# A graph layer's first stage: x in 1 MB pieces into eight slots, weight products and edge tables made between the groups

### What is the reference?

```python
h = relu(layernorm(x))                                   # per row
hb = (h - mean(h, 0)) * rsqrt(var(h, 0) + eps) * gamma + beta   # over all 50000 rows
a_in  = segment_sum((hb @ W_in  + b_in )[src] * iw, dst)
a_out = segment_sum((hb @ W_out + b_out)[dst] * ow, src)
xi = concat(a_in, a_out) @ W_x2i + b_x2i                 # 50000 x 512
hh = hb @ W_h2h
gate, new = sigmoid(xi_i + hh_i), tanh(xi_n + hh_n)
out = x + new + gate * (hb - new)
```

### What was edited?

x is read for the first stage in 48 doubles of 1 MB (a partition's 8 rows of two groups are adjacent), then the last full group and the rest. Eight group slots hold them: xs and the upper part of pres. The third stage uses the same assignment of rows to groups, so its pieces are the halves of such pairs. Products and tables use two PSUM banks between groups 3 and 16; the turned h has three slots of two banks instead of four. The small transfers are issued by ACT, the matrices by SP, the clears begin once the matrices have landed and go three ahead, and gathers 4 to 6 are issued behind the last clears. The first stage's loop is written out.

```diff
+    def by_group(a):
+        pairs = a[0:2 * DOUBLES * GROUP, :].rearrange("(g p h r) f -> p g h (r f)", p=P, h=2, r=ROWS)
...
+    x_doubles = x[0:2 * DOUBLES * GROUP, :].rearrange("(g p r) f -> g p (r f)", p=P, r=2 * ROWS)
...
-    CLEARS_AHEAD = 2
+    CLEARS_AHEAD = 3
...
-        hT_ps1 = [[bank[2 * s + c] for c in range(KC)] for s in range(SLOTS)]
+        hT_ps1 = [[bank[2 * s + c] for c in range(KC)] for s in range(T_SLOTS)]
+        prep_ps = bank[2 * T_SLOTS:2 * T_SLOTS + 2]
...
+        AT_EDGES, AT_TABLES, AT_WT, AT_M = 3, 7, 8, (10, 11, 13, 14)
...
 def _(sp):
-            over_groups(sp, load1)
+            def load1(k):
+                before(sp, h_ready, 2 * k + 1, X_SLOTS)
+                sp.dma_start(x1_double[k % SLOTS], x_doubles[k]).then_inc(x_in[k % SLOTS], 16)
+            for k in range(SLOTS // 2):
+                load1(k)
+            sp.dma_start(Wmsg[:, IN], W_in.rearrange("(c p) n -> p c n", p=P)).then_inc(matrices_in, 16)
...
+            for k in range(SLOTS // 2, DOUBLES):
+                load1(k)
...
 def _(pool):
+            pool.wait_ge(matrices_in, 5 * 16)
+            for k in range(CLEARS_AHEAD):
+                pool.dma_start(pre_by_p[:, k * CLEAR * H2:(k + 1) * CLEAR * H2], zeros).then_inc(pre_cleared[k], 16)
+            def clears(first, last):
+                with pool.Fori(first, last) as i:
+                    for k in range(CLEARS_AHEAD):
+                        pool.wait_ge(pre_cleared[k], i * 16)
+                        pool.dma_start(pre_by_p[:, bass.ds((i * CLEARS_AHEAD + k) * (CLEAR * H2), CLEAR * H2)],
+                                       zeros).then_inc(pre_cleared[k], 16)
+            clears(1, 8)
...
             pool.wait_ge(edge_tables, 1)
-            for t in range(GATHERS_AHEAD):
+            pool.wait_ge(M_ready, 2 * KC)
+            for t in range(SLOTS):
+                for d in range(2):
+                    gather(t, d)
+            clears(8, CLEARS // CLEARS_AHEAD)
...
+            for t in range(SLOTS, GATHERS_AHEAD):
                 for d in range(2):
                     gather(t, d)
...
 def _(act):
-            act.wait_ge(pads_set, 1)
-            act.wait_ge(M_ready, 2 * KC)
+            act.wait_ge(pads_set, 2)
+            for a, rows in ((dst, edge_rows_i[:, 0]), (src, edge_rows_i[:, 1]),
+                            (w_in_edge, edge_rows[:, 2]), (w_out_edge, edge_rows[:, 3])):
+                act.dma_start(rows[:, 0, :], a[0:P * P].rearrange("(t e) -> t e", e=P)).then_inc(edges_in, 16)
...
+            def save_products(group):
+                if group == AT_WT + 2:
...
+                        nc.scalar.copy(WmsgT[:, d], prep_ps[d].rearrange("p (c n) -> p c n", c=KC)).then_inc(WT_saved, 1)
+                for k, at in enumerate(AT_M):
+                    if group == at + 2:
+                        act.wait_ge(M_ready, k + 1)
+                        nc.scalar.copy(M[:, k // KC, k % KC, :], prep_ps[k % 2]).then_inc(M_saved, 1)
...
 def _(pe):
-            pe.wait_ge(edge_tables, 1)
-            pe.wait_ge(M_saved, 2 * KC)
-            def nodes1(group, turn, b):
+            def nodes1(group, b):
                 n_p, n_r = size(group)
                 pe.wait_ge(h_ready, group + 1)
-                before(pe, hT_used, group, SLOTS)
+                before(pe, hT_used, group, T_SLOTS)
...
+                if group == AT_EDGES:
+                    turn_edges()
+                if group == AT_WT:
+                    turn_weights()
```

More of the change, by code:

```diff
@@ L66, in build @@
     BODIES = FULL // SLOTS
+    X_SLOTS = 2 * SLOTS
+    DOUBLES = FULL // 2
+    T_SLOTS = 3
+    assert FULL == 2 * DOUBLES + 1 and SLOTS % 2 == 0
     assert 0 < REST and REST % (16 * REST_ROWS) == 0 and FULL - BODIES * SLOTS == 1 and KC == 2 and H2 == 2 * D
@@ L84, in build, with rows_of @@
     pre_by_p = pre.rearrange("(p r) f -> p (r f)", p=P)
[L86 to L91, removed]
+    def by_group(a):
+        pairs = a[0:2 * DOUBLES * GROUP, :].rearrange("(g p h r) f -> p g h (r f)", p=P, h=2, r=ROWS)
+        last = a[2 * DOUBLES * GROUP:FULL * GROUP, :].rearrange("(p r) f -> p (r f)", r=ROWS)
+        rest = a[FULL * GROUP:N, :].rearrange("(p r) f -> p (r f)", r=REST_ROWS)
+        return pairs, last, rest
+    x_groups, out_groups, pre_groups = by_group(x), by_group(out), by_group(pre)
+    x_doubles = x[0:2 * DOUBLES * GROUP, :].rearrange("(g p r) f -> g p (r f)", p=P, r=2 * ROWS)
+    def rows_of(groups, group, turn, b):
+        pairs, last, rest = groups
+        if isinstance(group, int) and group >= 2 * DOUBLES:
+            return last if group == FULL - 1 else rest
+        return pairs[:, bass.ds(turn * (SLOTS // 2) + b // 2, 1), b % 2, :].rearrange("p a f -> p (a f)")
     ctx = ExitStack()
@@ L187, in build @@
         GATHERED = NEW - 2 * SLOTS * D
-        assert CLEAR * H2 <= GATHERED
+        assert CLEAR * H2 <= GATHERED and 2 * 2 * KC * D <= NEW - GATHERED and 2 * SLOTS * H2 == SLOTS * ROWS * D
+        Wmsg, WmsgT = [pres_flat[:, GATHERED + k * 2 * KC * D:GATHERED + (k + 1) * 2 * KC * D].rearrange("p (d c n) -> p d c n", d=2, c=KC)
+                       for k in range(2)]
+        x1 = [xs[:, b] for b in range(SLOTS)] + [
+            pres_flat[:, NEW + b * ROWS * D:NEW + (b + 1) * ROWS * D].rearrange("p (r f) -> p r f", r=ROWS) for b in range(SLOTS)]
+        x1_double = [xs[:, 2 * k:2 * k + 2].rearrange("p b r f -> p (b r f)") for k in range(SLOTS // 2)] + [
+            pres_flat[:, NEW + k * 2 * ROWS * D:NEW + (k + 1) * 2 * ROWS * D] for k in range(SLOTS // 2)]
         xg = [[pres_flat[:, GATHERED + (d * SLOTS + b) * D:GATHERED + (d * SLOTS + b + 1) * D] for b in range(SLOTS)] for d in range(2)]
@@ L215, in sems @@
             return [sem(name) for name in names.split()]
[L218 removed]
+        pool_const, pool_self, pads_set, edges_in, weights_in, matrices_in = sems("pool_const pool_self pads_set edges_in weights_in matrices_in")
         dve_self, rows_ready, edgeT_ready, edge_tables = sems("dve_self rows_ready edgeT_ready edge_tables")
@@ L258, in size, with over_groups @@
             return (REST_P, REST_ROWS) if isinstance(group, int) and group == GROUPS - 1 else (P, ROWS)
[L260 to L268, removed]
+        def over_groups(step):
+            for group in range(GROUPS):
+                step(group, group % SLOTS)
+        AT_EDGES, AT_TABLES, AT_WT, AT_M = 3, 7, 8, (10, 11, 13, 14)
         def over_groups3(engine, step):
@@ new lines, in _ @@
+            for k in range(SLOTS // 2):
+                load1(k)
+            sp.dma_start(Wmsg[:, IN], W_in.rearrange("(c p) n -> p c n", p=P)).then_inc(matrices_in, 16)
+            sp.dma_start(Wmsg[:, OUT], W_out.rearrange("(c p) n -> p c n", p=P)).then_inc(matrices_in, 16)
+            for d in range(2):
+                sp.dma_start(Wx[:, d], W_x2i[d * D:(d + 1) * D, :].rearrange("(c p) n -> p c n", p=P)).then_inc(matrices_in, 16)
+            sp.dma_start(Wh[:], W_h2h.rearrange("(c p) n -> p c n", p=P)).then_inc(matrices_in, 16)
@@ L364, in _, with load3 @@
+            for k in range(SLOTS // 2, DOUBLES):
+                load1(k)
+            sp.wait_ge(h_ready, 2 * DOUBLES - X_SLOTS + 2)
+            sp.dma_start(flat(x1[0]), x_groups[1]).then_inc(x_in[0], 16)
+            sp.dma_start(flat(x1[1][0:REST_P, 0:REST_ROWS]), x_groups[2]).then_inc(x_in[0], 16)
             sp.wait_ge(h_ready, GROUPS)
             sp.wait_ge(spare_used, 1)
-            def load3(what, group, b):
+            def load3(what, group, turn, b):
                 n_p, n_r = size(group)
[L369 to L373, removed]
+                rows, groups, loaded = (xs, x_groups, x3_in) if what == "x" else (pres, pre_groups, pre_in)
+                sp.dma_start(flat(rows[0:n_p, b, 0:n_r]), rows_of(groups, group, turn, b)).then_inc(loaded[b], 16)
@@ L375, in store3 @@
             def store3(group, turn, b):
                 n_p, n_r = size(group)
[L377 to L381, removed]
+                sp.dma_start(rows_of(out_groups, group, turn, b), flat(results[b % 2][0:n_p, 0:n_r])).then_inc(out_stored[b % 2], 16)
@@ L386, in nodes3 @@
                 if following:
-                    load3("x", group + SLOTS, b)
+                    load3("x", group + SLOTS, turn + 1, b)
                 store3(group, turn, b)
                 if following:
-                    load3("pre", group + SLOTS, b)
+                    load3("pre", group + SLOTS, turn + 1, b)
             for group in range(SLOTS):
-                load3("x", group, group)
+                load3("x", group, 0, group)
             for d in range(2):
@@ L395, in _ @@
             for group in range(SLOTS):
-                load3("pre", group, group)
+                load3("pre", group, 0, group)
             over_groups3(sp, nodes3)
@@ L403, in _ @@
         def _(pool):
[L404 to L408, removed]
             nc.gpsimd.memset(ident[:], 0.0)
@@ L417, in _ @@
             nc.gpsimd.memset(ones[:], 1.0).then_inc(pool_const, 1)
```

(174 more changed lines are left out.)

8 lines of the change are left out of this document (removed).

### Where does the old version spend its time?

One profiled execution on the slowest core, in us unless ns is written; L12 is line 12 of the kernel. 1 busy time (PEld: TensorE's weight loads), 2 busy tenths in 40 slices (PEclk: granted clock), 3 DMA queues, 4 the chain that ended last, 5 costly groups with the idle time before them and its releaser, 6 DMA issues.

```text
span 2448.0 us, 43529 instructions
## 1 busy us (share of the span) xinstructions
PE 2183.4 (89%) x10237; PEld 1676.0 (68%) x10237; DVE 2167.8 (89%) x7509; ACT 1551.6 (63%) x3058; POOL 1804.4 (74%) x1496
## 2 busy tenths in 40 slices
PE   3555554899999999999999999997999999999998
PEld 2444443577777777777777777775888888888886
DVE  3888887899999999999999999994999999999998
ACT  1666664566666666666666666665666666666665
POOL 3111112488888888888888888886999999999999
PEclk8555555999999999999999999999999999999999
DMA  8999996477777777777777778777777777777776
GB/s 330 398 398 400 403 399 251 101 125 124 123 124 124 124 123 124 124 124 123 123 125 124 123 123 125 123 124 137 247 284 278 275 278 279 283 282 280 276 275 228
DMA packets 147618, 516.21 MB, mean 211 GB/s; under 512 B 20844, under 2 KB 21624, under 8 KB 122616
## 3 DMA queue, kind: packets, MB, share of 16 engines
q0 software_dynamic: 90336, 259.32, 50.8%
q1 hardware_dynamic: 57240, 256.43, 29.2%
HBM read 258.68 MB, written 256.98 MB: 211 GB/s over the span
## 4 chain that ended last, share of the span: by engine, by line
DMA 36%; POOL 30%; issue 14%; DVE 13%; ACT 4%; PE 2%; SPq 1%; POOLq 0%; DVEq 0%; ACTq 0%
DMA pre_gates<-pres,rows_u 27%; POOL hs L481 10%; POOL hs L476 10%; DMA xs<-in_x 8%; POOL pres L444 6%; POOL pre_gates L458 2%; ACT hs L512 2%; DVE ln_stats L724 2%; POOL g L487 2%; DVE e_stats L805 1%; DVE out_lo L792 1%; DVE in_lo L787 1%; DVE junk L831 1%; ACT gT_hi L596 1%; DVE gT_lo L783 1%
## 5 line engine op out<-in xcount | busy, mean ns | idle before, releaser
L458 POOL DMA_INDIRECT pre_gates<-pres,rows_u x392 | 620.4, 1583 | 141.1 <-issue 115.9
L444 POOL DMA_INDIRECT pres<-in_x,gather_cols x392 | 385.4, 983 | 161.0 <-DMA pre_gates<-pres,rows_u 97.8
L512 ACT ACTIVATE hs<-xs,ln_b,ln_r 128x256 f32<-128x256 f32 (+1 forms) x782 | 416.1, 592 | 73.5 <-DMA xs<-in_x 73.5
L994 PE MATMUL psum<-ident,hs 128*128 128x128 f32 (+1 forms) x782 | 191.4, 426 | 179.8 <-ACT hs L512 179.7
L1026 PE MATMUL psum<-M_hi,gT_hi 128*128 128x512 f32 x784 | 326.8, 417 | 0.0
L1026 PE MATMUL psum<-Wh_hi,gT_hi 128*128 128x512 f32 (+1 forms) x782 | 311.3, 398 | 0.0
L1028 PE MATMUL psum<-M_hi,gT_lo 128*128 128x512 f32 x784 | 310.6, 396 | 0.0
L1027 PE MATMUL psum<-M_lo,gT_hi 128*128 128x512 f32 x784 | 309.6, 395 | 0.0
L1027 PE MATMUL psum<-Wh_lo,gT_hi 128*128 128x512 f32 (+1 forms) x782 | 309.6, 396 | 0.0
L1028 PE MATMUL psum<-Wh_hi,gT_lo 128*128 128x512 f32 (+1 forms) x782 | 308.2, 394 | 0.0
L994 PEld LDWEIGHTS psum<-ident,hs 128*128 128x128 f32 (+1 forms) x782 | 153.1, 223 | 218.5 <-issue 153.5
(11 more groups left out here) (148 smaller groups left out, 5331.5 us busy)
## 6 DMA issues: line engine op xcount, KB each, us to landing
pre_gates<-pres POOLq DMA_DIRECT2D x98, 1024.0 KB, 7.5
xs<-in_x SPq DMA_DIRECT2D x194, 512.0 KB, 5.3
pres<-pre_gates SPq DMA_DIRECT2D x97, 1024.0 KB, 6.9
out<-g SPq DMA_DIRECT2D x97, 512.0 KB, 4.8
pres<-in_x,gather_cols POOLq DMA_INDIRECT x392, 3.7
pre_gates<-pres,rows_u POOLq DMA_INDIRECT x392, 4.9
Wx<-in_L_gnn_W_x2i POOLq DMA_DIRECT2D x2, 512.0 KB, 8.4
xs<-in_x SPq DMA_DIRECT2D x2, 336.0 KB, 6.6
```

The costliest lines, as they stand in the source:

```text
L444: nc.gpsimd.indirect_dma_start(out=xg[d][t % SLOTS], out_offset=None, in_=x, in_offset=bass.IndirectOffsetOnAxis(ap=gather_cols[:, t, d:d ...
L458: nc.gpsimd.indirect_dma_start(out=pre, out_offset=bass.IndirectOffsetOnAxis(ap=rows_u[:, t % SLOTS, d:d + 1], axis=0), in_=pre_new[d][t % ...
L512: ins = nc.scalar.activation(hs[0:n_p, b, j, :], xs[0:n_p, b, j, :], ACT.Relu, bias=ln_b[0:n_p, bass.ds(group, 1), j], scale=ln_r[0:n_p, b ...
L994: ins = transpose(hT_ps1[b][c][:, j * n_p:(j + 1) * n_p], hs[0:n_p, b, j, c * P:(c + 1) * P], ident[0:n_p, 0:n_p])
```

### How fast was the old version?

| | |
|---|---|
| median of 3 runs | 2457.25 us (2452.89 to 2457.93) |
| the profiled execution | 2449.6 us, its span 2448.0 us |
| busy share of the span | PE 89%, DVE 89%, POOL 74%, PEld 68%, ACT 63% |
| clears, x, pre_gates, out: issue to landing | 7.5, 5.3, 6.9, 4.8 us (medians) |

### What was expected?

Transfers were taken to bound the kernel up to about 404 us; clears ending at 398 to 403 us plus 5 us of gathers put the first scatter near 407 instead of 460, 51 of 53 us kept: 2406 us, range 2394 to 2426.

### Did it help?

The kernel now needs 1.4% less time.

The changed kernel takes 2423.1 us (2421.0 to 2425.1, 4 runs) beside 2456.5 us before; the ratio is 0.986, with an interval of [0.9845, 0.9875]: 33 us faster, a gain of 1.4%, clear of the noise. The forecast was 51 us. The profiled execution of before is 3.3 us under its fastest timed one, so the last 5 us are not laid to any stage.

The account below looks back on a forecast made before the run.

Parts of the forecast that it names:

- Transfers bound the stage, at 398 GB/s for 156.3 MB, 392 us: First stage: moving x (51.2 MB), clears of pre_gates (103.0 MB) and weights (2.1 MB) takes 392 us at 398 GB/s.
- Groups start at 10 to 20 us: First stage: DVE takes its first group at perhaps 10 to 20 us, after ACT's 21 small transfers, instead of 43.
- 98 groups at 3.1 us, 304 us: First-stage loop: if x gets what DVE asks, 98 groups take 3.1 us each instead of 3.68, 304 us.
- x through at 325 to 335 us, its scatter ready at 382 to 392: First stage: x ends at 325 to 335 us instead of 403.6; 56.5 us later its scatter is ready.
- The clears end at 398 to 403 us and set the first scatter: Before the first scatter: 392 us of transfers, about 3 of start, 3 to 8 of thinner traffic while clears run alone.
- First scatter at 407 us, 53 us earlier: End of first stage: clears, then gathers 4 to 6, put the first scatter near 407 us instead of 460.
- kept back 2 us more: Total: of the 53 us by which the first scatter comes earlier, the forecast kept 51.
- Gathers 4 to 6 behind the last clears cost 5 us: Before the first scatter: gathers 4 to 6 wait behind the last clears, adding some 5 us.
- The later stages keep their pace, at the risk of 0.8 us a group for pieces with gaps between their rows: Later stages unchanged; risk: last stage's half-pairs cost 0.8 us in 98 groups, 78 us lost, 2484 us; slower had chance 0.04.

### Why the forecast held in direction and missed 18 us

The main cause of the faster kernel is the loop of the first stage: its groups take 2.99 us each instead of 3.70 (67 and 54 of them in the 200 us from 150 on), because DVE no longer waits for x, and from the first group's square root to the column statistics (bn_mv) that is worth 75 us. Of the 0.7 us a group, 0.57 was waiting for x (31 us in 54 groups); the other 0.1 us is shorter work of DVE in a group, which goes with the written-out loop and was not tried apart. It took both halves of the change. With the eight slots kept and x loaded in 0.5 MB pieces, the kernel took 2458.6 us, no faster than before; with 1 MB pieces and only 2 MB of x in flight, it took 2603.7 us (a harsher limit than the 2 MB of before, as a 1 MB slot comes free only when both its groups are done). The main cause of the shortfall is the 21 small transfers issued by ACT, 79 us instead of the 10 to 20 foreseen: issued by SP and POOL instead they leave a kernel of 2394.7 us, and with the clears held until they had landed it took 2394.6 us, against 2423.1.

The forecast said "faster" with a chance of 0.94 and "same" with 0.02. The gain of 1.4% is clear of the noise, but by a mark of 2% it counts as the same, and so would every time of the forecast's own range from 2408 to 2426 us: the chances were surer than the range.

- *Transfers bound the stage, at 398 GB/s for 156.3 MB, 392 us.* Half right. Before the change the rate was 402 GB/s from 150 to 350 us, a little above the 398 used; in full flow it rose to 424 GB/s, at which the same bytes take 369 us. The floor was lower than forecast, and the kernel was further above it, because from 80 to 150 us only 141 and then 199 GB/s were moved.
- *Groups start at 10 to 20 us.* This is the step that failed. The first square root ran at 82.4 us. The forecast names no row for this price, and the trace of before already spoke against it: there SP's twelve edge transfers alone took 21 us to issue, from 2.2 to 23.3 us, and the one-row transfers among them grew longer from one to the next (two of them below). In the kernel after, ACT's 21 ran behind 4 MB of x and the matrices and then beside three clears, and two one-row transfers alone held it for 21.6 and 21.2 us.

```profile
3.03 0.34 SPq L351 DMA_DIRECT2D edge_rows_i<-in_dst  x1
...
15.24 8.03 SPq L351 DMA_DIRECT2D edge_rows<-in_edge_weight_n  x1
```

- *98 groups at 3.1 us, 304 us.* Right in size: 293 us from the first square root to the first bn_mv, at 2.97 to 2.99 us a group. It stood under the condition that x gets what DVE asks, and the only thing named for that was the bytes in flight. These alone do not give it: with eight slots and 0.5 MB pieces a group still took 3.70 us. That the pieces became larger too, which the forecast did not count on, is luck.
- *x through at 325 to 335 us, its scatter ready at 382 to 392.* The sum itself has a slip: 10 to 20, 304 and 6 us make 320 to 330. It missed through the start: the last statistics ended at 368.7 us. With the small transfers on SP and POOL, and ACT's first square root at 18.4 us, bn_mv began at 312.4 us.
- *The clears end at 398 to 403 us and set the first scatter.* They set it, but late: POOL stopped after 24 clears, at 77.9 us, to wait for the edge tables and products, which hung on ACT, and took them up at 143.1 us; the last were issued at 416.4 us. With 48 clears ahead of that stop, the last were issued by 376.4 us, DVE's path set the scatter at 418.8 us, and the kernel took 2411.1 us. With the small transfers on SP and POOL, or with the clears held until these had landed, the clears set the scatter as forecast, at 408.2 and 404.7 us.
- *First scatter at 407 us, 53 us earlier.* Measured 433.1, 27.0 us earlier. The two kernels in which ACT starts early have 408.2 and 404.7, so the rest of the sum lands within 3 us once the failed step is mended. The time missed by 17 us only, where the scatter missed by 26: the sum took the scatter of before from the profiled execution of 2449.6 us but took the gain off the median of 2457.25 us, 7.7 us apart, and kept back 2 us more. This is luck; the two kernels with the scatter where the forecast had it took 2394.7 and 2394.6 us, 11 us under its 2406.
- *Gathers 4 to 6 behind the last clears cost 5 us.* The mechanism was right and the size off: 11 us. One such gather took 12.5 us to land, and bn_mv to scatter took 57.3 us instead of the 46.2 of the kernel with 48 clears ahead, whose last clears were long issued.
- *The later stages keep their pace, at the risk of 0.8 us a group for pieces with gaps between their rows.* They did: 1986.2 us from first scatter to end, 1987.9 before. The output's landings did grow, 5.6 us from 4.8, but POOL is busy 100% there and sets the pace.

The Trainium skill (DMA: Bandwidth & Descriptors, Queues, rings and completion order) says that each DMA engine takes turns between the queues it has work for, packet by packet. By that rule, if its packets are those that the profile counts, a queue with packets half as large gets half as many bytes as the other while both have work waiting. The run with 0.5 MB pieces agrees: 7841 packets of x against 7700 of the clears in 200 us, 3.6 and 7.3 KB each. ACT's queue did not get equal turns by that count in the kernel after (995 packets from 20 to 75 us, against 3015 of the clears); how its few packets are spread over the 16 engines was not tried, and why a one-row transfer's issue takes 21 us, when one of 128 rows takes under 1, stays open. Shown is that it takes 21 us where the clears begin with the engines still full of x and ACT's own transfers (412 GB/s from 12 to 16 us), and 1 to 6 us where the clears were held back, or where only 2 MB of x went ahead of them (178 GB/s in those 4 us).

The Trainium skill (DMA: Bandwidth & Descriptors, Issuing engines are not separate DMA queues) says that issuing from several engines saves only the issuing engine's time, usually small beside the transfer itself. Here that time was 79 us on an engine that the loop needed, so where it was spent mattered.

### What carries over to other kernels?

Where two streams share the DMA engines at full load, compare their packets per queue in the profile: equal counts, with one stream's consumer waiting, suggest that the smaller contiguous piece is what starves it, and larger pieces helped here where more slots alone did not. Keep small transfers off the queue of an engine that the first work needs, or issue them before the bulk is in flight: their price in a quiet stretch says nothing of that under load. Before an in-order engine stops to wait for another's product, see how much of its own independent work is still unissued.

### What did the runs show of the hardware that was not expected?

- The issue of one small transfer by ACT took 0.3 to 1.1 us with the DMA engines nearly idle, and up to 21.6 us where three 1 MB clears followed 4 MB of x without a gap; with 2 MB of x ahead of the same clears none took over 6 us.
- Two streams of 1 MB transfers moved 424 GB/s, where 0.5 MB loads with two clears moved 402; but 0.5 MB loads with three clears and eight slots moved 424 too (150 to 350 us in each). So larger packets were not needed for the higher rate. More bytes in flight may have raised it, but that is not shown: with the small transfers on SP and POOL and as many bytes allowed in flight, 150 to 300 us had 403 GB/s.
- Clears alone, three in flight, moved 407 GB/s (380 to 405 us of the kernel after) and 427 GB/s (360 to 390 us of the one with the small transfers on SP and POOL) with nothing read beside them.
